# A decoder layer on one core: rows of score maxima transposed by VectorE in 32x32 blocks instead of by TensorE, and the router multiplication with its operands exchanged

## The diff under test

The maxima: GpSimd multiplies the 128x16 maxima by a 0/1 mask of four blocks of 32 partitions (`in_block`), which gives 128x4x16, and splits that into three bf16 parts (five operations on 64 numbers per partition, before four on 16). VectorE transposes the 128x256 bf16 result in 32x32 blocks, SBUF to SBUF. Two DMAs, for eight rows each, put it into the query stack. The score matmul then has 96 + 16 = 112 rows instead of 99: of the four blocks only one is not zero for a query. TensorE's transpose, its PSUM slot and VectorE's copy out of PSUM are gone. `max_p` and `max_t` have one buffer each, before two.

The router: before, 128 tokens at a time were TensorE's stationary operand and the weights (8 columns) moved. Now the weights are stationary, in four groups of columns, and the tokens move, 4x32 of them through each group; VectorE transposes the 128x128 result out of PSUM in blocks before it adds the bias.

The string of steps is another one.

```diff
-KM = KR + PARTS
+BLOCKS = 4
+ROWS_IN = 2
+KM = KR + ROWS_IN * BLOCKS * 2
 STEPS = (
-    "aaaaaammmmmmmmmmrmeeameemeeeeewmrmmeemwmemeeemeeweeeweemrmwwwwamemoameememekveewmerkmeememwmeemeemeewwevmmeeememowowwwro"
+    "aaaaaammmmmmmvmmvmmmreemeeemmreemeeewwawmemeemeemeeweemmreeewowwwaamemeeememeememorekkwwmmeeememeeemwwemmeoeemewwwwrmo"
...
-        max_r = sba("max_r", [P, G * QT])
-        max_p = [sba(f"max_p{i}", [P, PARTS, G * QT], BF16) for i in range(2)]
-        max_t = [sba(f"max_t{i}", [PARTS * G * QT, P], BF16) for i in range(2)]
+        in_block = sba("in_block", [P, BLOCKS])
+        max_r = sba("max_r", [P, BLOCKS, G * QT])
+        max_p = sba("max_p", [P, ROWS_IN, BLOCKS, 2, G * QT], BF16)
+        max_t = sba("max_t", [P, ROWS_IN, P], BF16)
...
# SP
-                    sp.wait_ge(v_free, NO.v["max_rows", n] + 1)
-                    sp.dma_start(q_stack[kind][KR:KM, G * u:G * (u + 1), :].rearrange("p h t -> p (h t)").rearrange("p (c t) -> p c t", t=P),
-                                 max_t[n % 2][:, :]).then_inc(max_in[n % AHEAD_ROWS], 16)
+                    sp.wait_ge(maxt_ready, n + 1)
+                    for half in range(ROWS_IN):
+                        row = KR + 2 * BLOCKS * half
+                        sp.dma_start(q_stack[kind][row:row + 2 * BLOCKS, G * u:G * (u + 1), :].rearrange("p h t -> p (h t)").rearrange("p (c t) -> p c t", t=P),
+                                     max_t[:, half, :]).then_inc(max_in[n % AHEAD_ROWS], 16)
# GpSimd
-                    nc.gpsimd.tensor_copy(max_p[i][:, 0, :], max_q[i][:, :]).then_inc(maxp_step, 1)
...
-                    nc.gpsimd.tensor_tensor(max_p[i][:, 2, :], max_r[:, :], max_p[i][:, 1, :], ALU.subtract).then_inc(maxp_ready, 1)
+                    nc.gpsimd.tensor_tensor(max_r[:, :, :], max_q[i][:, :].unsqueeze(1).to_broadcast([P, BLOCKS, G * QT]),
+                                            in_block[:, :].unsqueeze(2).to_broadcast([P, BLOCKS, G * QT]), ALU.mult).then_inc(maxp_step, 1)
...
+                    nc.gpsimd.tensor_copy(first, max_r[:, :, :]).then_inc(maxp_step, 1)
...
+                    nc.gpsimd.tensor_tensor(max_r[:, :, :], max_r[:, :, :], first, ALU.subtract).then_inc(maxp_step, 1)
...
+                    nc.gpsimd.tensor_copy(middle, max_r[:, :, :]).then_inc(maxp_step, 1)
...
+                    nc.gpsimd.tensor_tensor(last, max_r[:, :, :], middle, ALU.subtract).then_inc(maxp_ready, 1)
# TensorE
-                elif k == "max_rows":
-                    n = ev[1]
-                    slot = v_next(ev)
-                    pe.wait_ge(maxp_ready, n + 1)
-                    nc.tensor.transpose(slot[0:PARTS * G * QT, 0:P // 2].bitcast(BF16), max_p[n % 2][:, :, :].rearrange("p j c -> p (j c)"),
-                                        ident_b[:, :]).then_inc(v_full, 1)
...
-                    for q in range(QT):
-                        for kk in range(DC):
-                            last = nc.tensor.matmul(slot[:, q * E:(q + 1) * E], o_t[:, kk, q * P:(q + 1) * P], router_w[:, kk, :],
+                    for kk in range(DC):
+                        tokens = o_t[:, kk, :].rearrange("p (q g t) -> p g q t", q=QT, t=BLOCK)
+                        for g in range(P // BLOCK):
+                            last = nc.tensor.matmul(slot[BLOCK * g:BLOCK * g + E, :].rearrange("p (q t) -> p q t", t=BLOCK), router_w[:, kk, :], tokens[:, g],
                                                     start=(kk == 0), stop=(kk == DC - 1))
# VectorE
-                    if n >= 2:
-                        dve.wait_ge(max_in[(n - 2) % AHEAD_ROWS], 16 * ((n - 2) // AHEAD_ROWS + 1))
-                    dve.wait_ge(v_full, NO.v[ev] + 1)
-                    nc.vector.tensor_copy(max_t[n % 2][:, :], v_slot[NO.v[ev] % VS][0:PARTS * G * QT, 0:P // 2].bitcast(BF16)).then_inc(v_free, 1)
+                    if n:
+                        dve.wait_ge(max_in[(n - 1) % AHEAD_ROWS], 16 * ROWS_IN * ((n - 1) // AHEAD_ROWS + 1))
+                    dve.wait_ge(maxp_ready, n + 1)
+                    nc.vector.transpose(max_t[:, :, :].rearrange("p r t -> p (r t)"),
+                                        max_p[:, :, :, :, :].rearrange("p r g k c -> p (r g k c)")).then_inc(maxt_ready, 1)
...
-                    nc.vector.tensor_tensor(logits[:, b * QT:(b + 1) * QT, :], v_slot[NO.v[ev] % VS][:, route_at(b):route_at(b) + QT * E].rearrange("p (q e) -> p q e", e=E),
+                    nc.vector.transpose(by_token[:, :], v_slot[NO.v[ev] % VS][:, route_at(b):route_at(b) + P]).then_inc(by_token_ready, 1)
+                    dve.wait_ge(by_token_ready, b + 1)
+                    nc.vector.tensor_tensor(logits[:, b * QT:(b + 1) * QT, :], by_token[:, :].rearrange("p (q e) -> p q e", e=BLOCK)[:, :, 0:E],
```

More of the change, by code:

```diff
@@ L112 @@
 STEPS = (
-    "aaaaaammmmmmmmmmrmeeameemeeeeewmrmmeemwmemeeemeeweeeweemrmwwwwamemoameememekveewmerkmeememwmeemeemeewwevmmeeememowowwwro"
-    "samasseemaeemvesvmmememammsmeeewreesemmememwmeermaeemwwekmmemrwmeemwmeeemwwemeemamemammwemeemwmeemeeoeweeweeemmeommwwrme"
-    "meemeewwammeemwememkmmeewemeemewememeeemsomomeewwsmemeeaeemrsammesemewwemreemeememeaeewemmeeemwsweemvmeewweemermeeweemee"
-    "mwemmeoeewmeemeweememesememeewowwememeemeemeeweemeermeeemwwwweaememmeekmeemwoemeeemewememekmeemwoeemeemsmemeweermmeeewww"
@@ L117 @@
[L117 to L124, removed]
+    "aaaaaammmmmmmvmmvmmmreemeeemmreemeeewwawmemeemeemeeweemmreeewowwwaamemeeememeememorekkwwmmeeememeemeemwwemmeoeemewwwwrmo"
@@ new lines @@
+    "samaseesvmeemsmaeaeemwmeemvmsrmmeesemmrmeewwweeamemeeemeemkmmmwwwemeemewemeeermameemowemmeamemewemeemwweemeemmerkmsmmwow"
+    "wwemeemeemmeewemeemeamemewmemammewrmeemeweemmeeammoeaemmoeewweemmemeemeemeesmreemwwmeemeesmeeweeememwwwememeeewseeermeme"
+    "wsveemeemewweeoememweemeemsememeewweeomemememwreemeemeemewwmmmeekmeemwweemmeeakeemmwemreeemewemmeesememweemmeemewwowreem"
+    "meeememeemeemeewweeemmemeewweomemoearmemwweeememaememwweeememvmemeeweememmeewweeemememeevoremeemeemmeewwweeemmeoweemesme"
@@ new lines @@
+    "wwweemevmeemeokemckermmaeemceemeewmemcewweememevcseemmmeeewwwememeeememeewwrmememeaemsevemameeermwwemseeameemeewweeemesm"
+    "cemewweeemmeeweecememecemewwweemmesmeremeemeeomeewweeemmmeeweemeomeewwwememeeeoweeermmesmeewmemeekemkeemmwowememeeewwmer"
+    "meemeemeemeemeemeewwmeemeecewreeemewwweeememeweeemmewemeeemewoemmeveememewweomemevmemeeweemmmeeewwremeemekmmewemeeomesem"
+    "ckmeemwwweeemmoeewwemeeememeveemmecesreemcwweemecesemewwemeemevmemeeewemecememeeweveemmseewwwemeeecemmeeewesemmemeerwwee"
@@ L125 @@
+    "meemewoweemecmesemkesemmeweemeemkeemmweeemmewemeemeweemeemeweeememwrememeeewoemeemeemeewememeeewmemeewemeeomeewemeeecwww"
+    "wemmmeervemeemwemomeesmekcmmvemeemkmmeewmeeemvemeemcmeweeememwememeeemewwemeemevmremeeeweeemmewmeemeewmemmeeewweememeewe"
+    "ecmeemrewweeemmeeweeecmemeweemeemewememeeewememeeeweememmecewerececeweoeeweceeeeweeeweeeweeeeeweeeweoeeweeeweeeweeeweeww"
     "oocccccc")
@@ L219, in __init__ @@
             k = ev[0]
-            if k in ("max", "max_rows", "out", "route", "place", "value_biases"):
+            if k in ("max", "out", "route", "place", "value_biases"):
                 self.v[ev] = v
@@ L291, in decoder_layer @@
         logits = sb("logits", [P, TT, E])
+        by_token_ready = sem("by_token_ready")
         ident = sb("ident", [P, P])
@@ L332, in decoder_layer @@
         maxp_ready = sem("maxp_ready")
+        maxt_ready = sem("maxt_ready")
         max_in = [sem(f"max_in{i}") for i in range(AHEAD_ROWS)]
@@ L515, in place @@
                 return vec.tensor_copy(self.slot_i, self.slot_f)
+        by_token = route_space[:, 0:P]
+        assert Routing(route_space, 0, QT).used - 2 * QT >= P
         batch_rows = [Routing(route_space, b * QT, (b + 1) * QT) for b in range(B)]
@@ L710, in attention_gpsimd @@
                                             pattern=[[1, P]], channel_multiplier=-1).then_inc(const_made, 1)
+                    nc.gpsimd.memset(in_block[:, :], 1.0).then_inc(const_made, 1)
+                    pool.wait_ge(const_made, 11)
+                    nc.gpsimd.affine_select(out=in_block[:, :], in_=in_block[:, :], compare_op=ALU.is_ge, fill=0.0, base=0,
+                                            pattern=[[-BLOCK, BLOCKS]], channel_multiplier=1).then_inc(const_made, 1)
+                    pool.wait_ge(const_made, 12)
+                    nc.gpsimd.affine_select(out=in_block[:, :], in_=in_block[:, :], compare_op=ALU.is_gt, fill=0.0, base=BLOCK,
+                                            pattern=[[BLOCK, BLOCKS]], channel_multiplier=-1).then_inc(const_made, 1)
+                    nc.gpsimd.memset(max_p[:, 1, :, 1, :], 0.0).then_inc(const_made, 1)
                 elif k == "pads":
@@ L738, in attention_gpsimd @@
                     pool.wait_ge(v_free, NO.last_max(n) + 1)
-                    if n >= 2:
-                        pool.wait_ge(v_full, NO.v["max_rows", n - 2] + 1)
                     if n:
                         pool.wait_ge(maxp_ready, n)
```

(27 more changed lines are left out.)

## The computation

```python
x = layernorm(x + attn(x, x, x, ..., causal=True))
x = layernorm(x + attn(x, ctx, ctx, ..., causal=False))
# attn: scores = Q @ K^T / sqrt(16); a = softmax(scores); (a @ V) @ wo + bo
router_weights = softmax(x @ router_w + router_b)      # 2048 tokens x 8 experts
topw, topi = top_k(router_weights, 2); topw = softmax(topw)
x = layernorm(x + sum_k topw_k * (gelu(x @ w1[e_k] + b1) @ w2[e_k] + b2))
```

## Baseline

| | |
|---|---|
| median of 3 runs | 980.44 us (978.06 to 981.84) |
| the profiled execution | 977.55 us, of which the trace spans 975.8 us |
| PE busy | 943.1 us (97%), 5812 instructions |
| PE weight loads busy | 551.2 us (56%) |
| DVE busy | 593.7 us (61%) |
| ACT busy | 557.3 us (57%) |
| POOL busy | 341.0 us (35%) |
| chain that ended last | PE 87%, PEld 3%, DVE 3%, DMA 2%, all others 5% |

### Its profile

One profiled execution on the slowest core, in us unless ns is written; L12 is line 12 of the kernel. 1 busy time (PEld: TensorE's weight loads), 2 busy tenths in 40 slices (PEclk: granted clock), 3 DMA queues, 4 the chain that ended last, 5 costly groups with the idle time before them and its releaser, 6 DMA issues.

```text
span 975.8 us, 18808 instructions
## 1 busy us (share of the span) xinstructions
PE 943.1 (97%) x5812; PEld 551.2 (56%) x5813; DVE 593.7 (61%) x1006; ACT 557.3 (57%) x1164; POOL 341.0 (35%) x465
## 2 busy tenths in 40 slices
PE   7899999999999999999999999998998999999995
PEld 4456543533445445333543334234898999999974
DVE  4657798788777887787787788863431211212226
ACT  3354566677765656777666766785343444444442
POOL 3465853534325435313446036112441111111115
PEclk9799999999999999999999999998999999999998
DMA  7363323213114111201624022002231344334225
GB/s 218 99 168 81 92 78 97 56 45 92 43 52 115 50 66 34 66 2 41 215 92 149 4 69 64 12 21 62 44 116 39 118 129 124 120 106 140 49 75 199
DMA packets 93899, 84.04 MB, mean 86 GB/s; under 512 B 37638, under 2 KB 87302, under 8 KB 93702
## 3 DMA queue, kind: packets, MB, share of 16 engines
q1 hardware_dynamic: 85436, 63.93, 23.6%
q0 software_dynamic: 5360, 16.82, 5.0%
q10 hardware_dynamic: 3040, 2.49, 1.0%
HBM read 38.63 MB, written 12.63 MB: 53 GB/s over the span
## 4 chain that ended last, share of the span: by engine, by line
PE 87%; PEld 3%; DVE 3%; DMA 2%; POOL 1%; issue 1%; ACT 1%; PEldq 0%; ACTq 0%; POOLq 0%; DVEq 0%
PE o_bank L946 16%; PE a_bank L929 16%; PE v_slot L893 11%; PE v_slot L1433 11%; PE a_bank L1427 9%; PE a_bank L858 6%; PE a_bank L876 4%; PE v_slot L897 4%; PE v_slot L957 3%; PE o_bank L1427 3%; PE v_slot L898 2%; PEld a_bank L1427 1%; DVE max_q L1116 1%; PEld v_slot L1433 1%; DMA b_sa_bk<-in_sa_bk 1%
## 5 line engine op out<-in xcount | busy, mean ns | idle before, releaser
L1062 ACT ACTIVATE probs<-a_bank 128x512 f32<-128x512 f32 (+1 forms) x688 | 360.3, 591 | 143.4 <-PE a_bank L929 138.0
L1116 DVE TENSOR_REDUCE max_q<-v_slot 128x1 f32<-128x1024 f32 (+3 forms) x352 | 397.8, 1169 | 69.6 <-PE v_slot L893 43.6
L929 PE MATMUL a_bank<-q_stack_cross,k_stack_cross 99*128 99x512 bf16 x512 | 162.8, 381 | 0.6 <-ACT probs L1062 0.3
L1439 ACT ACTIVATE hidden<-a_bank,b 128x128 f32<-128x128 f32 x216 | 79.1, 367 | 144.4 <-PE a_bank L1427 132.8
L893 PE MATMUL v_slot<-k_stack_cross,q_stack_cross 96*128 96x512 bf16 x512 | 148.5, 379 | 0.2 <-DVE max_q L1116 0.2
L1433 PE MATMUL v_slot<-stack_or_weights,hidden 128*128 128x256 f32 x576 | 130.3, 379 | 0.0
L946 PE MATMUL o_bank<-probs,v_cross 128*32 128x512 f32 x1024 | 129.5, 601 | 0.0
L1433 PEld LDWEIGHTS v_slot<-stack_or_weights,hidden 128*128 128x128 f32 x576 | 106.7, 190 | 13.0
L1427 PE MATMUL a_bank<-x_col,stack_or_weights 128*128 128x128 f32 x864 | 109.8, 277 | 2.6 <-issue 2.6
L929 PEld LDWEIGHTS a_bank<-q_stack_cross,k_stack_cross 99*128 99x128 bf16 x512 | 45.3, 97 | 118.4 <-ACT probs L1062 67.0
L1427 PEld LDWEIGHTS a_bank<-x_col,stack_or_weights 128*128 128x128 f32 x864 | 105.9, 194 | 4.9 <-issue 3.2
(11 more groups left out here) (215 smaller groups left out, 1084.3 us busy)
## 6 DMA issues: line engine op xcount, KB each, us to landing
k_stack_cross<-parts SPq DMA_DIRECT2D x96, 128.0 KB, 2.4
stack_or_weights<-in_e_w SPq DMA_DIRECT2D x12, 1024.0 KB, 6.5
stack_or_weights<-parts SPq DMA_DIRECT2D x91, 128.0 KB, 2.4
q_stack_cross<-parts SPq DMA_DIRECT2D x48, 128.0 KB, 2.4
inputs<-in_ctxT POOLq DMA_DIRECT2D x4, 1024.0 KB, 6.1
stack_or_weights<-in_e_w SPq DMA_DIRECT2D x8, 512.0 KB, 5.2
x_slots<-slots_in SPq DMA_DIRECT2D x116, 32.0 KB
y_got<-token_out SPq DMA_DIRECT2D x11, 256.0 KB, 8.1
```

Source lines behind the costliest of these rows:

```text
L929: last = nc.tensor.matmul(bank[:, i * cols:(i + 1) * cols], lhs, q_stack[kind][0:KM, G * u + j, q0:S], start=True, stop=True)
L1062: nc.scalar.activation(probs[tile % PB][:, js[0]:js[-1] + 1, q0:S], a_bank[at % AS][:, 0:len(js) * (S - q0)].rearrange("p (j t) -> p j t", ...
L1116: nc.vector.tensor_reduce(most, rows, X, ALU.max, negate=True).then_inc(v_free, 1)
L1439: nc.scalar.activation(hidden[:, f, :], h_bank[f % HB][:, 0:P], ACT.Gelu, bias=b1[:, bass.ds(e * FC + f, 1)]).then_inc(flow.gelu_done, 1)
```

## Timing with the edit

New time over old: 0.988, so faster.

The kernel after takes 968.14 us (median of 4 runs, 965.75 to 969.24), the kernel before 981.14 us in the runs beside them (978.06 to 981.91): a ratio of 0.988, with a 95% interval of 0.9861 to 0.9898. The spans of the two profiled executions differ by less, 975.8 - 966.0 = 9.8 us, because the one of before (977.55 us) was a quick one of its kind.

The account below looks back on a forecast made before the run. The prediction took TensorE in the attention stage as the bound and summed 5.4 + 2.8 + 4.5 = 12.7 us off it at most, of which it took 10. It forecast 970.5 us, range 961 to 981.

Parts of the forecast that it names:

- TensorE sets the time, so what it no longer does is gained, if the others stay behind it: Attention stage: TensorE, busy 199.97 of 200 us, bounds the kernel; 12.7 us at most comes off it, 10 taken.
- A transposition holds TensorE for 0.17 us, 5.4 us in all: Attention's maxima: from its start at 404.05 to the next score matmul at 404.22; 32 transpositions give 5.4 us.
- The first transposition waited 2.8 us for GpSimd; some of that returns: First maxima transposition: TensorE can do other work in its 2.8 us wait; some returns elsewhere at the start.
- The router: 7.5 us become 3, a gain of 4.5 us: Router's 64 matmuls: busy 7.5 us; four column groups would give 2 us, counted as 3, a gain of 4.5.
- 112 rows for 99 cost nothing: Attention's score matmuls: 112 rows for 99 with the same columns, counted as nothing.
- VectorE's transposition about twice the copy's 0.22 us, GpSimd perhaps 0.5 us more per unit, both hidden: Maxima in attention: VectorE about 7 us more over 32 units, GpSimd perhaps 0.5 us per unit, both hidden behind TensorE.
- The strongest way to the other side: VectorE waits for GpSimd's chain and a single buffer, TensorE for slots, 986 us: Attention's maxima: half a microsecond lost in each of 32 units, about 986 us; slower by over 0.5% had chance 0.11.
- a doubt about the start: Start, where the order is new: some of the first 2.8 us wait returns elsewhere, so 10 us taken of 12.7.

## Looking back

### Why the prediction was right, and where its steps were not

The forecast was 970.5 us with 961 to 981, and 68% for faster; the kernel takes 968.14 us against 981.14. The sign, the size and the main reason, work taken off TensorE, held. The main cause, with its numbers: TensorE no longer transposes the maxima, so it no longer waits in line for them, and that allows an order of steps in which the work taken off it is a gain. In the traces PE's busy time falls from 943.1 to 929.4 us and its idle time grows from 32.7 to 36.6 us, so that 9.8 us of span are left. By the spacing of starts the transpositions held TensorE for 8.4 us and the router's exchange saves 4.2 us. The clock has a part that was not separated: by mean granted clocks of 0.986 and 0.990, TensorE spent about 27 us at the lower of its two levels before and 19 us after.

All of this comes only with the new order. With the same code in the old order the kernel took 995.79 us, 17 us more than before. The new order is no gain by itself either: with the old maxima and the old router in it the kernel took 1046.28 us, TensorE waiting 53.1 us for GpSimd ahead of its transpositions, and with the new maxima and the old router 969.86 us.

That the number came out so near is in part luck. The forecast added up TensorE time in the old order's terms and counted it almost in full; in the old order that sum was wrong by 27 us, and in the new one its terms are off in both directions, as the list shows.

- *TensorE sets the time, so what it no longer does is gained, if the others stay behind it.* Half true. With 128 idle transpositions added to the kernel after, 13.8 us of TensorE's time, it took 6 to 7 us more. With 256 masking matmuls taken out of it, 15 us by their spacing, it took 3 to 5 us less than with the router's slot freed early alone (967.56 us). TensorE, VectorE, GpSimd and the transfers are tied by one order, and shortening uncovers waits: in the second case PE's idle time rose by 8.2 us. The size of the second gain is uncertain, its interval overlaps with that of the kernel that it is compared with.
- *A transposition holds TensorE for 0.17 us, 5.4 us in all.* Too small by what it does to the matmul in front. In the kernel before, a score matmul of 512 columns stands 0.31 us ahead of the transposition of 48 columns, and 0.22 us ahead of another matmul of its own kind, as the timeline shows:

```profile
403.74 0.39 PE L929 MATMUL a_bank<-q_stack_cross,k_stack_cross 99*128 99x512 bf16 x1
404.05 0.10 PEld L904 LDWEIGHTS v_slot<-ident_b,max_p 128*48 128x48 bf16 x1 [0.23 <-issue]
```

  That is 0.26 us each, 8.4 us for 32. The Trainium skill ("TensorEngine Tiling (Array Packing)", section "Key Properties") says that a change of tiling mode drains TensorE; the trace has 0.09 us more ahead of the matmul of 48 columns and 0.11 us more behind it (0.17 against the 0.06 from one 128-column matmul to the next), which fits, but no trace here names the mode, so that this is the reason is not shown.
- *The first transposition waited 2.8 us for GpSimd; some of that returns.* Right, and worth little. With other work put into this wait of the kernel before, it took 977.64 us against 979.4, and the interval reaches no change.
- *The router: 7.5 us become 3, a gain of 4.5 us.* The matmuls are busy for 2.5 us, and by the spacing of starts a batch's 16 matmuls cost 0.65 us instead of 1.71, 4.2 us less in all, so the estimate from the column groups held. In the time it is worth less: 2 us in the new order (969.86 us without it, 968.14 with it, with intervals that overlap). In the old order it was worth nothing (981.64 against 978.7), because of a term that the forecast did not have: VectorE's small addition now reads two SBUF tensors and was held until a GpSimd operation ended, 2.21 us instead of 0.19, with a PSUM slot in hand that TensorE waited for. With the slot given back by the operation in front of it, the router's half took 976.57 us against 980.03.
- *112 rows for 99 cost nothing.* Right: the score matmuls of 512 columns take 381 ns before and after.
- *VectorE's transposition about twice the copy's 0.22 us, GpSimd perhaps 0.5 us more per unit, both hidden.* The sizes held (0.45 us; GpSimd's busy time grew by 17.3 us, 0.54 us a unit). Hidden they are only in the new order: there VectorE waits 41.3 us in all for GpSimd's steps, and TensorE's idle time is only 3.9 us more than before. In the old one the maxima's half alone took 993.05 us.
- *The strongest way to the other side: VectorE waits for GpSimd's chain and a single buffer, TensorE for slots, 986 us.* This is what happens in the old order, and rather by single long waits than by half a microsecond everywhere. VectorE waited 5.5 us at one place for its one buffer, whose transfer stood in SP's queue behind others that were not ready. Such waits for the buffer come to 14.1 us in all there, to 3.2 us in the kernel after. With all transfers sent right behind their transpositions the kernel took 985.63 us instead of 993.05. The forecast named the new order once, as a doubt about the start; it is what the gain stands on.

What stays open: the maxima's half in the old order is still 6 us slower than the kernel before once its transfers are sent at once. Most of that arises in the first 130 us, and its parts (the longer way of the rows, the clock) were not taken apart. No run shows either what the new order could give to the kernel before with only its transpositions put later: the new string as it stands costs that kernel 67 us, since TensorE waits 53.1 us for GpSimd.

### What to carry to other kernels

In a kernel whose engines all follow one fixed order, a change of who does what can't be judged in the old order: here the router's half alone measured +1.7 us, the maxima's half +14 and the new order +67, and all three together -12 (by the ratios). Price taken-out work by the spacing of starts on both sides of it, and don't expect all of it to arrive: here, with VectorE about 80% busy, about half of added TensorE time did, and a third or less of what was taken out. And let an operation that may be held by another engine never be the one that gives a shared buffer back.

### What the runs showed of the hardware that was not expected

- A VectorE addition of 128x32 float32 took 0.19 us, but 0.86 to 2.24 us when both inputs were in SBUF and a GpSimd operation on 128x1024 float32 had 0.8 us or more to go; it ended within 0.1 us of GpSimd's each time. With one input in PSUM it took 0.19 us in the midst of such an operation. VectorE's reductions out of PSUM beside the same GpSimd operations kept their 1.2 us.
- A wait of TensorE can cost more than its length: after waits of 2.7 us and of 5.5 us its granted clock was 0.50 (1.2 GHz) for 4 us and more, and two matmuls of 512 columns took 1.03 us instead of 0.60. After a wait of 0.5 us at the same place it stayed at 1.00. By the mean granted clock the kernel in the old order with both halves spent 52 us at that level, the kernel after 19 us and the kernel before 27 us.
- A transposition in blocks of 128x256 bf16 in SBUF takes VectorE 0.45 us, one of 128x128 float32 out of PSUM 0.32 us.
